# First attention of a four-layer gated model on one core: loop by pairs of heads over four sequences, with queries and keys in short rings

## The diff under test

In phase 0 the loop now goes over pairs of heads. A slot `e` takes the scores of pair `e` in all four sequences (`sp`), the queries and keys of pair `e + 2`, the transposes of pair `e - 1`, one of the eight value tiles, the value product of pair `e - 2`, and the output projection of pair `e - 3`. The slots of neighbouring groups overlap, so that a group's first pairs are made while the group before it ends. Queries and keys stay in rings of three tiles each. The scores of the two heads of a pair alternate between the upper and the lower 64 rows and go to two PSUM banks. The projection is summed over the eight pairs in two PSUM banks of its own (`y_sum`), and `osum` adds it to `x` once for a group; both rings of banks have three banks in place of four. Inputs `x0` and `c0` are doubled, for an even and an odd group, in the room that the rings leave free. The last group's list has eleven slots; in slots 6 to 8 stands the gate of the next phase, and in 7 to 10 the split of six expert weights (`w`), where eight were split within the phase before. The raw weights of the second attention (`raw1`) lie elsewhere, and the load of the expert weights there waits until they are read.

```diff
-LAG0 = (("s0", 0, 1), ("al", 5, 2), ("e0", 1, 1), ("t", 3, 1), ("av", 4, 2), ("wo", 8, 4))
-V0_LATE = 3
-FIRST0 = {4: [("wabs",)], 6: [("wsum",)], 7: [("w0", 3)]}
+LEAD0 = 2
+FIRST0 = {0: [("w0", 3)], 1: [("wabs",)], 2: [("wsum",)]}
+EARLY = 6
 AHEAD = 8
 
...
 
+def first_attention(part, following, dve, pe):
+    def slot(e, n):
+        order = []
+        if 0 <= e < T0:
+            order += [("sp", e, n), ("s0", 2 * e, n), ("s0", 2 * e + 1, n)]
+        if 0 <= e + LEAD0 < T0:
+            order += [("k0", e + LEAD0, n)]
+        if 0 <= e < T0:
+            order += [("e0", 2 * e, n), ("e0", 2 * e + 1, n)]
+        if 0 <= e + LEAD0 < T0:
+            order += [("q", e + LEAD0, n)]
+        if 0 <= e - 1 < T0:
+            order += [("t", 2 * e - 2, n), ("t", 2 * e - 1, n)]
+        if 0 <= e + 2 < 2 * GB:
+            order += [("v0", (e + 2) % GB, (e + 2) // GB, n)]
+        if 0 <= e - 2 < T0:
+            order += [("av", e - 2, n), ("al", e - 2, n)]
+        if 0 <= e - 3 < T0:
+            order += [("wo", e - 3, n)]
+        if e - 3 == T0 - 1:
+            order += [("osum", n)]
+        return order
+    if part == "begin":
+        return slot(-2, 1) + slot(-1, 1)
+    ahead = {0: dve[0:1], 1: dve[1:2], 2: dve[2:3], 3: pe[0:2], 4: pe[2:]}
+    if following == 0:
+        ahead[1] = dve[1:2] + [("c0",)]
+        ahead[4] = [("x0",)]
+    else:
+        for t, ks in {6: (0, 1), 7: (2, 3), 8: (4,)}.items():
+            ahead[t] = [("gate", k) for k in ks]
+        ahead[8].append(("ct",))
+        for t, es in {7: (0,), 8: (1, 2), 9: (3, 4), 10: (5,)}.items():
+            ahead[t] = ahead.get(t, []) + [("w", e) for e in es]
+    order = []
+    for t in range(T0 + 3 if part == "last" else T0):
+        now = {n: slot(t - T0 * n, n) for n in (-1, 0, 1)
+               if not (part == "first" and n < 0 or part == "last" and n > 0) and (n == 0 or t < T0)}
+        merged = [e for n in sorted(now) for e in now[n]]
+        order += sorted(merged, key=lambda e: RANK0[e[0]]) + ahead.get(t, [])
+        if part == "first":
+            order += FIRST0.get(t, [])
+    return order + ([("split",)] if following == 1 else [])
+RANK0 = {"sp": 0, "s0": 1, "k0": 2, "e0": 3, "q": 4, "t": 5, "v0": 6, "av": 7, "al": 8, "wo": 9, "osum": 10}
 def stages(phase, part, following):
 
     if phase in ATTENTION:
         return attention(phase, part, following)
     dve, pe = front(following)
     if phase == 0:
-        order = []
-        for j in range(T0):
-            order += [("q", j), ("k0", j)]
-            if part == "first":
-                order += FIRST0.get(j, [])
-        order += [("v0", 0)] + dve + [("v0", j) for j in range(1, 2 * GB - V0_LATE)]
-        for t in range(CH + 8):
-            for name, lag, every in LAG0:
-                c = t - lag
-                if c >= 0 and c % every == every - 1 and c < CH:
-                    order.append((name, c // every))
-            if t < V0_LATE:
-                order.append(("v0", 2 * GB - V0_LATE + t))
-            if t == 12:
-                order += pe
-            if following == 0:
-                order += {6: [("c0",)], 14: [("x0",)]}.get(t, [])
-            if following == 1 and t >= 8 and t % 2 == 0 and (t - 8) // 2 < AHEAD:
-                order.append(("w", (t - 8) // 2))
-            if following == 1 and CH <= t < CH + GATES[1]:
-                order.append(("gate", t - CH))
-            if following == 1 and t == CH + GATES[1]:
-                order.append(("ct",))
-        return order + ([("split",)] if following == 1 else [])
+        return first_attention(part, following, dve, pe)
     if phase == 1:
         hidden = lambda e: [("h1", e), ("h3", e), ("hi", e)] if e < NE0 else []
         order = hidden(0) + hidden(1) + hidden(2)
         for e in range(NE0):
-            if part == "first" and 2 <= e < 2 + NE0 - AHEAD:
-                order.append(("w", AHEAD + e - 2))
+            if part == "first" and EARLY + e < NE0:
+                order.append(("w", EARLY + e))
             order += hidden(e + 3)
             if e in (5, 6, 8, 9):
                 order.append(("qc", (5, 6, 8, 9).index(e)))
...
-        d = [s for s in order if s[0] in D_STAGES]
-        self.a_ring = self.d_ring = 2 if phase in ATTENTION else 3 if phase == 1 else RING
+        d = [s for s in order if s[0] in D_STAGES and (phase, s[0]) != (0, "wo")]
+        self.a_ring = self.d_ring = 2 if phase in ATTENTION else 3 if phase < 2 else RING
         self.na, self.nd = -(-len(a) // self.a_ring) * self.a_ring, -(-len(d) // self.d_ring) * self.d_ring
...
-        x0_hi, c0_hi, x0_lo, c0_lo = (rounded[k].rearrange("p (k n) -> p k n", k=KT)
-                                      for k in ("x0_hi", "c0_hi", "xnT", "ctxT"))
+        x0_hi, x0_lo, c0_hi, c0_lo = ([rounded[k].rearrange("p (k n) -> p k n", k=KT),
+                                       rounded[z][:, o:o + KT * GT].rearrange("p (k n) -> p k n", k=KT)]
+                                      for k, z, o in (("x0_hi", "work_q", 2048), ("xnT", "work_q", 3072),
+                                                      ("c0_hi", "work_k", 2048), ("ctxT", "work_k", 3072)))
+        x0T, c0T = ([region[k].rearrange("p (k n) -> p k n", k=KT),
+                     region[z][:, 3072:4096].rearrange("p (k n) -> p k n", k=KT)]
+                    for k, z in (("xnT", "work_q"), ("ctxT", "work_k")))
         wo0 = w_attn[:, 3 * n:].rearrange("p (t f) -> p t f", t=T0)
         wo0_parts = [z[3].rearrange("p (t f) -> p t f", t=T0) for z in (w0_hi, w0_lo)]
-        head_hi = rounded["w_ffn"][:, hi_at[3] + T0 * D:behind].rearrange("p (s t n) -> p s t n", s=2, t=T0)
-        head_lo = rounded["head_out"].rearrange("p (s t n) -> p s t n", s=2, t=T0)
+        o = hi_at[3] + T0 * D
+        head_hi = rounded["w_ffn"][:, o:o + 2 * GT].rearrange("p (s n) -> p s n", s=2)
+        head_lo = rounded["head_out"][:, 0:2 * GT].rearrange("p (s n) -> p s n", s=2)
+        head_0 = region["head_out"][:, 0:2 * GT].rearrange("p (s n) -> p s n", s=2)
...
-        qT0 = work_q[:, :].rearrange("p (t n) -> p t n", t=T0)
-        kT0 = work_k[:, :].rearrange("p (t n) -> p t n", t=T0)
+        qT0 = work_q[:, 0:3 * GT].rearrange("p (t n) -> p t n", t=3)
+        kT0 = work_k[:, 0:3 * GT].rearrange("p (t n) -> p t n", t=3)
...
-        raw1 = region["prob"][:, 0:1536]
+        raw1 = w_ffn[:, 0:1536]
...
+        def made(st, count, *key):
+            if key in (st.seg.ka if count == "a" else st.seg.kd):
+                return (st.a if count == "a" else st.d)(*key) + 1
+            prior = step_of(0, st.i - 1)
+            return (prior.a if count == "a" else prior.d)(*key[:-1], key[-1] + 1) + 1
...
-            for i in range(1, NG):
-                st = step_of(0, i - 1)
-                sp.wait_ge(d_full, st.d("v0", 2 * GB - 1) + 1)
-                sp.dma_start(ctxT[:, :, :], t["ctxT"][i]).then_inc(ctx_in, 16)
-                if i == 1:
+            sp.dma_start(c0T[1], t["ctxT"][1]).then_inc(ctx_odd, 16)
+            for i in range(NG - 1):
+                sp.wait_ge(d_full, step_of(0, i).d("v0", GB - 1, 1, 0) + 1)
+                if i + 2 < NG:
+                    sp.dma_start(c0T[i % 2], t["ctxT"][i + 2]).then_inc((ctx_in, ctx_odd)[i % 2], 16)
+                if i == 0:
+                    sp.wait_ge(raw1_read, 1)
                     sp.dma_start(w13[:, 0:MIDDLE], t["w13"][:, 0:MIDDLE]).then_inc(w_in["ffn"], 16)
...
                     elif stage == "al":
 
-                        b, half = divmod(at[0], 2)
-                        tiles = slice(4 * half, 4 * half + 4)
-                        pool.wait_ge(a_done, st.a("av", *at) + 1)
-                        pool.tensor_tensor(head_lo[:, b % 2, tiles, :], head_out[:, b % 2, tiles, :],
-                           head_hi[:, b % 2, tiles, :].bitcast(F32), ALU.subtract).then_inc(head_split, 1)
+                        j, n = at
+                        pool.wait_ge(a_done, st.a("av", j, n) + 1)
+                        pool.tensor_tensor(head_lo[:, j % 2, :], head_0[:, j % 2, :], head_hi[:, j % 2, :].bitcast(F32),
+                                           ALU.subtract).then_inc(head_split, 1)
...
-                    elif stage == "s0":
-                        c, = at
-                        b, e, half = c // 4, c % 2, c % 4 // 2
-                        bank = open_d(st, *key)
-                        if c == 0:
-                            pe.wait_ge(a_done, st.a("q", T0 - 1) + 1)
-                            pe.wait_ge(d_done, st.d("k0", T0 - 1) + 1)
-                        pe.matmul(bank[:, :], identb[:, :], causal[:, :, :], start=True, stop=False,
-                                  skip_group_check=True)
-                        for m in range(4):
-                            rows_ = slice(64 * e, 64 * e + 64)
-                            mm = pe.matmul(bank[:, m * P:(m + 1) * P], qT0[rows_, 4 * half + m, b * P:(b + 1) * P],
```

(124 more changed lines are left out.)

35 lines of the change are left out of this document (19 added, 16 removed).

## The computation

```python
def _L0_xattn_ref(keys, queries, values, Wq, Wk, Wv, Wo):
    q = jnp.einsum('bsd,hde->bhse', queries, Wq)
    k = jnp.einsum('bsd,hde->bhse', keys, Wk)
    v = jnp.einsum('bsd,hde->bhse', values, Wv)
    scores = jnp.einsum('bhqe,bhke->bhqk', q, k) / jnp.sqrt(jnp.float32(HD))
    scores = jnp.where(tril, scores, NEG_INF)
    attn = jax.nn.softmax(scores, axis=-1)
    out = jnp.einsum('bhqk,bhke->bhqe', attn, v)
    concat = out.transpose(0, 2, 1, 3).reshape(B, S, H * HD)
    return concat @ Wo
...
x = x + jnp.tanh(g_xattn[0]) * _L0_xattn_ref(ctx_1024, _layernorm(x, axis=-1), ctx_1024, ...)
x = x + jnp.tanh(g_ffn[0]) * _L0_ffn_ref(_layernorm(x, axis=-1), ...)   # 16 experts, 4 chosen, 2 shared
# three more layers, each an attention and a feed-forward
```

## Baseline

| What | Value |
|---|---|
| median of 3 runs | 1518.9 us (1518.18 to 1523.03) |
| time of the profiled execution | 1521.27 us |
| its span in the trace | 1519.6 us |
| PE busy | 1331.2 us (88%) |
| PEld busy | 1118.1 us (74%) |
| DVE busy | 907.8 us (60%) |
| ACT busy | 584.2 us (38%) |
| POOL busy | 469.2 us (31%) |
| granted TensorE clock, mean | 0.923 |

### Profiler output for the unedited kernel

One profiled execution on the slowest core, in us unless ns is written; L12 is line 12 of the kernel. 1 busy time (PEld: TensorE's weight loads), 2 busy tenths in 40 slices (PEclk: granted clock), 3 DMA queues, 4 the chain that ended last, 5 costly groups with the idle time before them and its releaser, 6 DMA issues.

```text
span 1519.6 us, 28792 instructions
## 1 busy us (share of the span) xinstructions
PE 1331.2 (88%) x11554; PEld 1118.1 (74%) x11554; DVE 907.8 (60%) x2028; ACT 584.2 (38%) x1064; POOL 469.2 (31%) x549
## 2 busy tenths in 40 slices
PE   5899999999698999999786786689988799988997
PEld 4677787877587888888665563468877677767997
DVE  5864728366567675766467756855656355544774
ACT  3261534426343233332365441135552265542232
POOL 0260524417374323333334443201110221110332
PEclk9999999999898999999788877799998899996998
DMA  5100000010310212121500000000000000000000
GB/s 201 56 2 1 15 1 15 2 58 33 112 56 31 82 42 79 48 71 42 174 2 2 2 2 1 0 2 30 16 16 1 1 16 16 16 2 1 15 15 28
DMA packets 20452, 49.47 MB, mean 33 GB/s; under 512 B 4760, under 2 KB 11680, under 8 KB 19040
## 3 DMA queue, kind: packets, MB, share of 16 engines
q1 hardware_dynamic: 20320, 47.64, 9.1%
HBM read 45.40 MB, written 2.23 MB: 31 GB/s over the span
## 4 chain that ended last, share of the span: by engine, by line
PE 60%; DVE 15%; issue 11%; ACT 5%; POOLq 4%; POOL 3%; DVEq 2%; DMA 0%; ACTq 0%
PE d_bank L974 12%; PE a_bank L974 9%; PE s_pair L974 9%; PE t_pair L974 4%; PE t_pair L1138 3%; PE t_pair L1254 2%; PE s_pair L1254 2%; PE s_pair L1094 2%; PE d_bank L1094 2%; POOLq L932 2%; PE s_pair L1130 2%; PE a_bank L1185 2%; DVE xn L1715 2%; PE t_pair L1170 1%; PE t_pair L1157 1%
## 5 line engine op out<-in xcount | busy, mean ns | idle before, releaser
L1792 DVE TENSOR_REDUCE cmxs<-s_pair 128x8 f32<-128x1024 f32 x96 | 117.1, 1220 | 70.4 <-PE s_pair L1130 69.3
L1138 PE MATMUL t_pair<-work_q,work_k 32*128 32x128 f32 x1536 | 151.6, 315 | 0.0
L1130 PE MATMUL s_pair<-work_k,work_q 32*128 32x256 f32 x768 | 115.8, 421 | 31.7 <-DVE cmxs L1792 15.8
L1138 PEld LDWEIGHTS t_pair<-work_q,work_k 32*128 32x128 f32 x1536 | 127.3, 203 | 2.3
L846 POOL TENSOR_TENSOR work_k_r<-work_k,work_k_r 128x512 fp32r<-128x512 f32 x56 | 73.8, 1317 | 155.9 <-ACT work_k_r L1525 155.9
L1130 PEld LDWEIGHTS s_pair<-work_k,work_q 32*128 32x128 f32 x768 | 75.3, 200 | 47.4 <-DVE cmxs L1792 23.1
L825 POOL TENSOR_TENSOR rstds<-nv,minus_half 128x4 f32<-128x4 f32 x30 | 32.6, 1086 | 249.6 <-DVE nv L1699 249.5
L875 POOL TENSOR_TENSOR prob<-prob,rden 128x512 f32<-128x512 f32 x64 | 66.5, 1040 | 97.0 <-DVE rden L1809 96.4
L1525 ACT ACTIVATE work_k_r<-work_k 128x512 fp32r<-128x512 f32 x56 | 35.4, 632 | 144.1 <-DVE work_k L1902 125.1
L1135 PE MATMUL t_pair<-c_hi 12*128 12x128 bf16 x768 | 89.0, 228 | 2.0 <-ACT c_hi L1449 1.8
L910 POOL TENSOR_TENSOR c_hi<-cmxs,ones 128x16 bf16<-128x16 f32 x48 | 10.8, 225 | 218.3 <-DVE cmxs L1792 218.0
(11 more groups left out here) (548 smaller groups left out, 4262.6 us busy)
## 6 DMA issues: line engine op xcount, KB each, us to landing
x_hi<-coef_rows SPq DMA_DIRECT2D x16, 512.0 KB, 3.6
c_hi<-coef_rows SPq DMA_DIRECT2D x16, 512.0 KB, 3.8
ctxT<-in_ctxT SPq DMA_DIRECT2D x12, 512.0 KB, 3.5
w_ffn<-in_w SPq DMA_DIRECT2D x3, 1024.0 KB, 7.0
w_ffn<-in_w SPq DMA_DIRECT2D x1, 2304.0 KB, 8.4
work_v<-in_ctx SPq DMA_DIRECT2D x4, 512.0 KB, 3.8
w_ffn<-in_we SPq DMA_DIRECT2D x1, 2048.0 KB
out<-x SPq DMA_DIRECT2D x4, 512.0 KB, 3.1
```

Of the source, the lines that this page charges most:

```text
L1130: mm_s = pe.matmul(s_pair[:, e, f * 256:(f + 1) * 256].rearrange("p (e k) -> p e k", e=2), qT[strip(r), f, seq], kTm[strip(r), f, :, seq], ...
L1138: mm_t = pe.matmul(t_pair[:, e, m * P:(m + 1) * P], kTm[strip(r), f, m % 2, seq_t], qT[strip(r), f, seq_t], start=False, stop=True)
L1792: dve.tensor_reduce(cmxs[:, j // 2 % 2, 2 * (j % 2):2 * (j % 2) + 2, :], s_pair[:, :, :].rearrange("p e (m k) -> p e m k", m=4), AX.X, ALU.max
```

## A guess before measuring

The prediction took TensorE to bound the kernel in the first attention, by matmul time and gaps. Its terms summed as 1519 - 35 - 10 - 3 + 6 = 1477 us; it predicted 1478 us, range 1460 to 1500.

## Timing with the edit

Faster: a run takes 2.6% less time than it did.

| | before | after |
|---|---|---|
| median | 1520.54 us (4 runs, 1518.18 to 1523.03) | 1481.58 us (4 runs, 1478.59 to 1485.74) |
| ratio | | 0.9743, 95% interval 0.9723 to 0.9763 |
| span of the profiled execution | 1519.6 us | 1483.6 us |

A forecast was written before the change was run, and what follows sets the result against it.

The forecast's parts named there:

- largest term: First attention's score matmuls: alternating the two row halves gives back 64 x 0.55 = 35 us, nearly all on the path.
- VectorE has slack: In the first attention TensorE is the limit; VectorE, like ScalarE and GpSimd, has time to spare; no size of its own.
- Small gaps, 3 us: In the first attention, overlapping neighbouring groups closes perhaps half of TensorE's small gaps, 3 us.
- End of the stage, 10 us back: At the first attention's end, the next stage's gate runs earlier, in slots 6 to 8 of the last group: 10 us back.
- Start and fewer early weights, 6 us lost: First slots need queries, keys and values at once, and two fewer expert weights are prepared early: 6 us charged.
- The way to slower: First attention: halves not side by side, 0.8 us bank waits in 32 slots; about 1533 us; slower by over 0.3%: 0.08.

## Looking back

### Why the prediction was right, and where its steps missed

The time was 1481.6 us, where 1478 with a range of 1460 to 1500 had been forecast. The mechanism of its largest term was right; that the sum came within 4 us is partly luck, as errors in its terms offset each other.

- **The main cause.** The scores of two heads, which use the upper and the lower 64 rows of TensorE, now alternate and run side by side: sixteen matmuls in 1.16 us, where eight took 1.16 us. With the halves kept apart in the new order the kernel took 1508.7 us, so alternation is worth 27 us of the 39; the order, the rings and all else without it are worth 12, which were not parted further. The forecast step was 35 us "nearly all on the path". The mechanism was right and the size too high: in steady groups it is 8.9 us a group (a period of 85.72 us against 76.83, 35.6 for four), but in the first group and in the tail TensorE waits for others anyway and some 8 us of it don't arrive. The Trainium skill, "TensorEngine Tiling (Array Packing)", section "Overview", gives up to twice the speed for a contraction of at most 64; the traces agree for these matmuls, 0.073 us each against 0.145.
- **VectorE has slack.** This step holds for steady slots of the new order and missed what made it so. With the same alternation put into the old order the kernel took 1511.9 us, a gain of 9 only, as TensorE then waited 31.6 us for the softmax chain in place of 1.3. Two chunks took 4.95 us there, as good as the 4.91 before, and VectorE was busy for 4.5 of them. With VectorE's row maximum and sum cut to 8 keys as well it took 1489.1 us, and with that cut alone 1518.1. So VectorE's 2.2 us a chunk, and the chain they stand in, were next in line in the old score stretch. The change lays the same work over the whole group, beside the query, key, value and output matmuls: a slot has 4.4 us of it in 9.41 us. The prediction counted the pace of matmuls and took the spreading for a side effect worth 3 us; it is what lets the alternation pay. The Trainium skill, "TensorEngine Tiling (Array Packing)", section "Performance Considerations", says that tiling speeds up TensorE but not the clearing of PSUM, which may become the bottleneck. The run in the old order agrees in part: its 31.6 us of waits come with a VectorE that takes 2.2 us a chunk, of which the maximum and the subtraction, 1.35 us, read PSUM.
- **Small gaps, 3 us.** Mis-sized. The steady period without any side-by-side work fell from 88.25 to 85.72 us, 2.5 us a group and 10.1 for four.
- **End of the stage, 10 us back.** This step failed. The wait for the gate fell from 9.9 to 2.6 us, but all waits at that border add to 15.0 us, where they were 12.9, and the granted clock is 0.50 to 0.84 through the 35 us from 335 to 370, where it was so for 20 us. Three things are seen in the new tail. The gate's ranking stands on VectorE ahead of the last pair's scores; with the gate moved behind them the kernel took 1474.9 us, 6.7 faster, though the waits stayed at 14.8 us in sum: TensorE's busy time fell from 19.3 to 16.1 us, at a granted clock of 0.86 in place of 0.73. GpSimd splits expert weights ahead of the last pair's low part and comes to it 2.1 us late. And VectorE's sum of the projection and the low part of the feed-forward's input come one behind the other before the next matmul, with 4.0 us of wait. The last two are read from the trace and were not tried. The prediction also read the 5 us before the old gate's end as a time in which nothing ran; TensorE stood, but VectorE was busy for 4.57 of them, with the gate.
- **Start and fewer early weights, 6 us lost.** Its size isn't settled. The first attention matmul is 4.2 us later, and one slot of the first group took 16.1 us in place of 9.4, with VectorE at work on weight scales that comes only once; but the first slots also hold less work than steady ones. The feed-forward's first group is 3.3 us longer, at a granted clock of 0.72 in place of 0.83 over its first 10 us; that the fewer early weights cause it isn't shown.
- **The way to slower.** It needed the halves not to run side by side and 0.8 us of bank waits in each slot. Neither occurred: a steady slot shows no wait at all, with rings of three banks.

The terms as measured: 27 us for the alternation and 12 for all else. Without the alternation the feed-forward starts 15.3 us earlier than before (388.20 for 403.45 us): 10.1 from tighter groups and some 5 left for start and tail together, and about 3 us are lost again behind that. So the forecast of 35 was 8 too high, and that of 7 us for all else (10 + 3 - 6) was 5 too low; that these nearly cancel is luck.

### What to carry to other kernels

Where matmuls contract over 64 rows only, try to alternate them between the two halves of the array; here they went into two PSUM banks, and one bank for both was not tried. Before counting on the gain, sum what the next engine does for the same unit of work: here VectorE's 4.4 us for two chunks against TensorE's 3.8 after the speedup took two thirds of it away (9 us left of 29), until projections were interleaved. Interleaving stages by a short slot gave a steady state without waits here, but look at the last slots by themselves, where work of the next stage laid in as filler can stand in front of the chain that ends the stage. And when such a tail gets faster, compare busy times and the granted clock as well as the waits: here the waits stayed as long as they were.

### What the runs showed of the hardware that I had not expected

With the sixteen matmuls issued as eight of one half and then eight of the other, the trace still shows the halves side by side for part of the way: 1.71 us for sixteen, against 1.16 alternated and 2 x 1.16 when a matmul over all 128 rows stands between. The second half's first row starts at 171.08 us while the first half's rows go on to 171.41. The Trainium skill, "TensorE: Matmul & The Clock Gate", section on packing small matmuls, says that matmuls start and end in program order and that only weight loads are pulled ahead. The rows as they stand don't agree with that, and the time of 1.71 us, less than two times 1.16, says that some work of the second half ran beside the first. The trace models the ends of matmuls, so which instruction moved isn't shown. For an experiment this means that here a plain exchange of loops didn't remove the whole of the overlap.

A second point is the clock at the tail. TensorE ran at full granted clock (1.00) from 327 to 333 us, then had no matmul for 4.3 us, from 333.0 to 337.3 us, and from 337.3 to 342.2 us the granted clock was 0.50, the lower of its two levels. The next transposes took 1.09 us in place of the 0.66 of the pair before, so the work behind this short gap was slower too.
